# An LSTM with residual on one core: the gates o and f share a PSUM bank and their input matmuls, g is summed from three places a column, and h0 is cut into two float16 parts

### Which function is being tuned?

```python
xW = jnp.einsum('ntd,dg->ntg', x, Wx) + b
c0 = jnp.zeros_like(h0)
def step(carry, xw_t):
    prev_h, prev_c = carry
    a = xw_t + prev_h @ Wh
    i = jax.nn.sigmoid(a[:, :Hdim])
    f = jax.nn.sigmoid(a[:, Hdim:2 * Hdim])
    o = jax.nn.sigmoid(a[:, 2 * Hdim:3 * Hdim])
    g = jnp.tanh(a[:, 3 * Hdim:])
    next_c = f * prev_c + i * g
    next_h = o * jnp.tanh(next_c)
    return ((next_h, next_c), next_h)
_, hs = jax.lax.scan(step, (h0, c0), jnp.swapaxes(xW, 0, 1))
return x + jnp.swapaxes(hs, 0, 1)
```

### Which lines change?

In the steps:

- o moves into the bank of f, as two columns per value of which the second is used; f has two columns per value in place of three, and its scan goes over 8 columns in place of 12. One set of three matmuls puts the input parts of o and f together, after the tanh of o has been read. g keeps three columns.
- TensorE waits for the scan of f ahead of its first matmul of o.
- The tanh of o goes straight into the table that the scan of h's low part multiplies by, and the product that added 1 to it is left out; the scan gets that 1 by another column of its second operand.

Ahead of the first step:

- The halves no longer go into the weights by a product on VectorE, but into the scales of the tanhs.
- h0 is scaled by a power of two and cut into two float16 parts; its gates are products of float16 parts, summed by one scan over all four gates. They were float32 matmuls.
- The low weights come from VectorE (they came from GpSimd), the second group's input sums from ScalarE (from VectorE); GpSimd ends on a small product for the first sums.
- Wh is loaded in two halves, and the rest of x after them.

```diff
-        f_cols, g_cols = (a[:, 0:N * X_PARTS] for a in (f_bank, g_bank))
-        f_sums = f_sum_bank[:, 0:N * X_PARTS]
+        of_cols = of_bank[:, 0:4 * N]
+        o_cols, f_cols = of_cols[:, 0:2 * N], of_cols[:, 2 * N:4 * N]
+        of_inputs = of_cols.rearrange("p (g m b s) -> p m g b s", g=2, m=M, b=B)[:, :, :, :, 1]
+        g_cols = g_bank[:, 0:N * 3]
+        f_sums = f_sum_bank[:, 0:N * 2]
+        tanh_o = low_by[:, :, 1]
...
-            pool.wait_ge(w_hi_done, 2)
-            pool.tensor_tensor(w_lo[:], w_scaled[:], w_hi[:], ALU.subtract).then_inc(w_lo_done, 1)
+            pool.wait_ge(tops_done, 3)
+            pool.wait_ge(cleared, 9)
+            pool.tensor_scalar(first_by[:, :, 2], first_by[:, :, 2], tops[:, 1:2], None, ALU.mult).then_inc(first_by_done, 1)
...
-            def put_one(ps, g, u, start):
+            def put(ps, gates, u, start):
                 for part in range(X_PARTS):
-                    mm = pe.matmul(ps, ident[:], xw_sb[:, :, u // HALF, g:g + 1, u % HALF, part], ...
+                    mm = pe.matmul(ps, ident[:], xw_sb[:, :, u // HALF, gates, u % HALF, part], ...
...
-                pe.wait_ge(f_sum_done, t + 1)
-                put_beside(f_ps, F, u_next, True)
-                pe.wait_ge(g_sum_done, t + 1)
+                if t > 0:
+                    pe.wait_ge(g_sum_done, t)
                 put_beside(g_ps, G, u_next, True)
...
                 pe.wait_ge(cell_in_done, 2 * (t + 1))
-                put_one(i_ps, I, u_next, True)
+                put(i_ps[:, :, 0], I, u_next, True)
                 pe.wait_ge(tanh_o_done, t + 1)
-                put_one(o_ps, O, u_next, True)
-                pe.wait_ge(h_hi_done, 2 * (t + 1))
+                put(of_inputs, slice(O, F + 1), u_next, True)
+                pe.wait_ge(h_hi_done, t + 1)
                 low_weights(f_ps, F)
                 low_weights(g_ps, G)
                 high_part(i_ps, w_hi, I, last=1)
...
                 low_part(i_ps, I).then_inc(i_done, 1)
+
+                pe.wait_ge(f_sum_done, t + 1)
                 high_part(o_ps, w_hi, O)
...
-            for g, ps in ((F, f_ps[:, :, 1]), (G, g_ps[:, :, 1]), (I, i_ps[:, :, 0]), (O, o_ps[:, :, 0])):
-                for m in range(M):
-                    for k in range(M):
-                        pe.matmul(ps[:, m], w_tile(wh_sb, m, g, k), h0_sb[:, k],
-                                  start=(m == 0 and k == 0), stop=False, skip_group_check=True)
+            for g in range(4):
+                both_parts(first_ps[:, g], g, start=(g == 0))
...
+            for chunk in range(C):
+                act.activation(xw_whole[:, 1, :, chunk], chunks_ps[:, chunk, UB:2 * UB].rearrange("p (q n) -> p q n", q=2),
+                               ACT.Identity, bias=bias_sb[:, chunk:chunk + 1], scale=scale_a[:, 0:1]).then_inc(xw_read, 1)
...
+            for k in range(M):
+                dve.wait_ge(w_hi_done, k + 1)
+                dve.scalar_tensor_tensor(out=w_lo[:, k], in0=wh_sb[:, k], scalar=scale_w[:, 0:1], in1=w_hi[:, k],
+                                         op0=ALU.mult, op1=ALU.subtract).then_inc(w_lo_done, 1)
...
-            def open_o(t):
-                dve.wait_ge(tanh_o_done, t + 1)
-                dve.tensor_scalar(low_by[:, :, 2], o_tanh, 1.0, None, ALU.add).then_inc(h_hi_done, 1)
```

More of the change, by code:

```diff
@@ L19 @@
 AHEAD = 2
+BLOCK = 1
 LAG = 2
@@ L86, in lstm_residual @@
         out_sb = sb("out_sb", [P, LAG + T, M, B])
[L88 removed]
+        of_bank = bank("of_ps")
         g_bank = bank("g_ps")
         i_bank = bank("i_ps")
[L91 removed]
+        first_bank = bank("first_ps")
         f_sum_bank = bank("f_sum_ps")
@@ L95, in lstm_residual, with flat @@
         xw_ps = bank("xw_ps")
-        f_cols, g_cols = (a[:, 0:N * X_PARTS] for a in (f_bank, g_bank))
-        f_ps, g_ps = (a.rearrange("p (m b s) -> p m s b", m=M, s=X_PARTS) for a in (f_cols, g_cols))
-        i_ps, o_ps = (a[:, 0:M * B].rearrange("p (m j b) -> p m j b", m=M, j=1) for a in (i_bank, o_bank))
-        f_sums = f_sum_bank[:, 0:N * X_PARTS]
-        f_sum = f_sums[:, 2::X_PARTS]
-        tanh_f = f_sum_bank[:, N * X_PARTS:N * (X_PARTS + 1)]
+        def flat(columns):
+            return columns[:].rearrange("p n e -> p (n e)")
+        of_cols = of_bank[:, 0:4 * N]
+        o_cols, f_cols = of_cols[:, 0:2 * N], of_cols[:, 2 * N:4 * N]
+        of_inputs = of_cols.rearrange("p (g m b s) -> p m g b s", g=2, m=M, b=B)[:, :, :, :, 1]
+        g_cols = g_bank[:, 0:N * 3]
+        o_ps, f_ps, g_ps = (a.rearrange("p (m b s) -> p m s b", m=M, b=B) for a in (o_cols, f_cols, g_cols))
+        o_sum = o_cols[:, 1::2]
+        o_ps = o_ps[:, :, 1:2]
+        i_ps = i_bank[:, 0:N].rearrange("p (m j b) -> p m j b", m=M, j=1)
+        f_sums = f_sum_bank[:, 0:N * 2]
+        f_sum = f_sums[:, 1::2]
+        tanh_f = f_sum_bank[:, N * 2:N * 3]
         scan_out = c_bank[:, 0:N * 3]
         cell = c_bank[:, 2:N * 3:3]
-        tanh_c = tanh_c_bank[:, 0:N]
-        g_sums = tanh_c_bank[:, N:N * (1 + X_PARTS)]
-        g_sum = g_sums[:, 2::X_PARTS]
         scan_by = c_bank[:, N * 3:N * 6]
         scan_i = scan_by[:, 1::3]
+        tanh_c = tanh_c_bank[:, 0:N]
+        g_sums = tanh_c_bank[:, N:N * 4]
+        g_sum = g_sums[:, 2::3]
+        tanh_o = low_by[:, :, 1]
+        first_cols = first_bank[:, 0:4 * N * 3]
+        first_ps = first_cols.rearrange("p (g m b s) -> p g m s b", g=4, m=M, b=B)
+        blocks = [(r, min(r + BLOCK, R)) for r in range(AHEAD, R, BLOCK)]
+        chunks_ps = xw_ps[:, 0:C * AHEAD * UB].rearrange("p (c n) -> p c n", c=C)
         h_low_out = h_all[:, 0:N * 4]
         h_minus = h_all[:, 19:19 + N * 4]
+        h_high_out = h_minus[:, 2::4]
         h_parts = h_all[:].rearrange("p (s x) -> p s x", s=2)[:, :, 3:18:4].rearrange("p s (m b) -> p s m b", m=M)
@@ L132, in lstm_residual @@
         w_last_done = sem("w_last_done")
-        h0_scaled = sem("h0_scaled")
+        h0_high_done = sem("h0_high_done")
+        h0_done = sem("h0_done")
+        first_by_done = sem("first_by_done")
+        first_done = sem("first_done")
+        first_sums_done = sem("first_sums_done")
         cleared = sem("cleared")
@@ L205, in put_beside @@
                 return pe.matmul(ps[:, :, 2], ident[:], x[:, :, 2], start=False, stop=not start, skip_group_check=True)
-            def put_one(ps, g, u, start):
+            def put(ps, gates, u, start):
                 for part in range(X_PARTS):
-                    mm = pe.matmul(ps, ident[:], xw_sb[:, :, u // HALF, g:g + 1, u % HALF, part], start=(start and part == 0),
-                                   stop=(not start and part == X_PARTS - 1), skip_group_check=True)
+                    mm = pe.matmul(ps, ident[:], xw_sb[:, :, u // HALF, gates, u % HALF, part],
+                                   start=(start and part == 0), stop=(not start and part == X_PARTS - 1), skip_group_check=True)
                 return mm
@@ L215, in low_weights, with both_parts @@
                     for m in range(M):
-                        pe.matmul(ps[:, m, 1], w_tile(w_lo, m, g, k), h_parts[:, 1, k],
-                                  start=False, stop=False, skip_group_check=True)
-            def both_parts(ps, g):
+                        mm = pe.matmul(ps[:, m, 1], w_tile(w_lo, m, g, k), h_parts[:, 1, k],
+                                       start=False, stop=False, skip_group_check=True)
+                return mm
+            def both_parts(ps, g, start=False):
                 for k in range(M):
@@ L222, in both_parts @@
                         mm = pe.matmul(ps[:, m, 0:2], w_tile(w_hi, m, g, k), h_parts[:, :, k],
-                                       start=False, stop=(k == M - 1), skip_group_check=True)
+                                       start=(start and k == 0 and m == 0), stop=(k == M - 1), skip_group_check=True)
                 return mm
@@ L237, in low_part, with input_product, step @@
                 return mm
-            def input_product(chunk, k, ts, n):
+            def input_product(out, chunk, k, first, last):
                 m, g = divmod(chunk, 4)
-                return pe.matmul(xw_ps[:, chunk * n * B:(chunk + 1) * n * B], w_tile(wx_sb, m, g, k),
-                                 x_sb[:, ts, k, :], start=(k == 0), stop=(k == KD - 1))
-            def step(r, u, inputs):
+                return pe.matmul(out, w_tile(wx_sb, m, g, k), x_sb[:, LAG + first * U:LAG + last * U, k, :],
+                                 start=(k == 0), stop=(k == KD - 1))
+            def step(r, u):
                 t = r * U + u
@@ L249, in step @@
                     pe.wait_ge(xw_cut, 2 * r + u // HALF + 2)
-                pe.wait_ge(f_sum_done, t + 1)
-                put_beside(f_ps, F, u_next, True)
-                pe.wait_ge(g_sum_done, t + 1)
+                if t > 0:
+                    pe.wait_ge(g_sum_done, t)
                 put_beside(g_ps, G, u_next, True)
[L254 to L261, removed]
```

(133 more changed lines are left out.)

117 lines of the change are left out of this document (45 added, 72 removed).

### Where does the old version spend its time?

The page is one execution under the profiler, slowest core; times in us unless marked ns, Lnnn a source line. Parts: engine busy times, 40 slices in busy tenths (PEclk is TensorE's granted clock), DMA queues, the critical chain, the costliest instruction groups (busy, mean ns, idle before and its releaser), DMA issues.

```text
span 1863.7 us, 123078 instructions
## 1 busy us (share of the span) xinstructions
PE 1848.1 (99%) x53210; PEld 1842.8 (99%) x53210; DVE 1329.0 (71%) x9825; ACT 920.8 (49%) x6645; POOL 5.8 (0%) x8
## 2 busy tenths in 40 slices
PE   8999999999999999999999999999999999999998
PEld 8999999999999999999999999999999999999997
DVE  5777777777777777777777777777777777777776
ACT  3445444555555554455454555444554445544543
POOL 1000000000000000000000000000000000000000
DMA  2000000000000000000000000000000000000000
GB/s 93 4 5 4 4 4 5 4 4 5 4 4 4 4 4 5 4 4 4 4 26 5 4 4 4 4 4 4 5 4 15 5 4 4 4 4 4 5 14 6
DMA packets 2241, 14.17 MB, mean 8 GB/s; under 512 B 416, under 2 KB 672, under 8 KB 1568
## 3 DMA queue, kind: packets, MB, share of 16 engines
q1 hardware_dynamic: 1696, 6.30, 0.9%
HBM read 4.20 MB, written 2.10 MB: 3 GB/s over the span
## 4 chain that ended last, share of the span: by engine, by line
PE 98%; DVE 1%; issue 0%; DMA 0%; ACT 0%; POOLq 0%; SPq 0%; POOL 0%; DVEq 0%
PE xw_ps L241 25%; PE o_ps L229 12%; PE i_ps L229 12%; PE f_ps L216 7%; PE f_ps L222 6%; PE g_ps L222 6%; PE g_ps L216 6%; PE o_ps L235 6%; PE i_ps L235 6%; PE o_ps L209 4%; PE i_ps L209 3%; PE f_ps L204 2%; PE g_ps L204 2%; PE g_ps L205 1%; PE f_ps L205 1%
## 5 line engine op out<-in xcount | busy, mean ns | idle before, releaser
L241 PE MATMUL xw_ps<-x_sb,wx_sb 128*128 128x32 f32 (+1 forms) x2016 | 616.5, 401 | 6.9 <-DVE wx_sb L366 6.9
L241 PEld LDWEIGHTS xw_ps<-x_sb,wx_sb 128*128 128x128 f32 x2016 | 505.9, 312 | 6.9 <-DVE wx_sb L366 6.9
L331 ACT ACTIVATE f_sum_ps<-f_sum_ps 128x4 f32<-128x4 f32 x1024 | 161.8, 158 | 668.6 <-DVE f_sum_ps L469 668.6
L229 PE MATMUL i_ps<-h_all,w_hi 128*128 128x2 f16 x4092 | 393.0, 165 | 0.0
L209 PEld LDWEIGHTS i_ps<-xw_sb,ident 128*128 128x128 bf16 x3072 | 372.9, 174 | 0.0
L469 DVE TENSOR_TENSOR_SCAN f_sum_ps<-sum_by,f_ps 128x12 f32<-128x12 f32 x1024 | 191.8, 187 | 242.2 <-PE f_ps L222 206.3
L229 PEld LDWEIGHTS i_ps<-h_all,w_hi 128*128 128x128 f16 x4092 | 266.2, 104 | 0.0
L491 DVE TENSOR_SCALAR low_by<-tanh_o 128x4 f32<-128x4 f32 x1024 | 176.4, 172 | 125.7
L216 PE MATMUL f_ps<-h_all,w_lo 128*128 128x2 f16 x4092 | 263.0, 169 | 1.9
L478 DVE SCALAR_TENSOR_TENSOR scan_plus<-f_sum_ps,c_half 128x4 f32<-128x4 f32 x1024 | 168.5, 165 | 121.6 <-ACT f_sum_ps L331 0.2
L222 PE MATMUL g_ps<-h_all,w_hi 128*128 128x4 f16 x4092 | 253.4, 168 | 0.0
(11 more groups left out here) (82 smaller groups left out, 4908.9 us busy)
## 6 DMA issues: line engine op xcount, KB each, us to landing
x_sb<-x_p SPq DMA_DIRECT2D x1, 1984.0 KB, 10.3
wx_sb<-w_x SPq DMA_DIRECT2D x1, 1024.0 KB, 5.2
wh_sb<-w_h SPq DMA_DIRECT2D x1, 1024.0 KB, 7.0
out_p<-out_sb SPq DMA_DIRECT2D x1, 1020.0 KB, 4.1
out_p<-out_sb SPq DMA_DIRECT2D x1, 512.0 KB, 2.9
out_p<-out_sb SPq DMA_DIRECT2D x1, 448.0 KB, 2.7
out_p<-out_sb SPq DMA_DIRECT2D x1, 68.0 KB, 1.6
x_sb<-x_p SPq DMA_DIRECT2D x1, 64.0 KB, 4.9
```

Of the source, the lines that this page charges most:

```text
L229: pe.matmul(ps[:, m, 0], w_tile(w, m, g, k), h_parts[:, 1, k], start=False, stop=False, skip_group_check=True)
L241: return pe.matmul(xw_ps[:, chunk * n * B:(chunk + 1) * n * B], w_tile(wx_sb, m, g, k), x_sb[:, ts, k, :], start=(k == 0), stop=(k == KD - 1))
L331: act.activation(tanh_f, f_sum, ACT.Tanh, scale=unscale_reg).then_inc(tanh_f_done, 1)
```

### How fast was the old version?

| | |
|---|---|
| Time, median of 3 runs | 1864.22 us (1864.18 to 1864.9) |
| Profiled execution, its own time | 1865.5 us |
| Its span | 1863.7 us |
| Granted TensorE clock, mean over the span | 1.0 |
| PE / DVE / ACT / POOL busy | 99% / 71% / 49% / 0% |
| Chain that ended last | PE 98%, DVE 1% |

### What was expected?

The prediction took the chain from h's high part to the next one, not matmul count, as the bound. From 1864.2 us it took 4 us for the steps and 3.5 us for the beginning: 1856.7 us, range 1846 to 1870 us.

### What happened to the run time?

The kernel needs nearly the same time, 0.21% more.

The changed kernel takes 1867.94 us (median; 1867.6 to 1868.81) where the kernel before took 1864.12 us beside it: ratio 1.0021, 95% interval 1.0013 to 1.0029. It is slower by 3.8 us, on the side that the prediction gave 0.16. The profiled spans are 1863.7 us before and 1866.4 us after.

What follows compares the result with a forecast made beforehand.

Steps and rivals of the forecast that it cites:

- the side that the prediction gave 0.16: Whole kernel: the outcome of being slower than before, chance 0.16, against 0.70 faster and 0.14 within 0.2%.
- What bounds a step: Each step: the chain between high parts of h sets 1.80 us; the two saved input matmuls lie off it.
- The shorter scan of f: f's scan, 8 columns for 12: 4 to 10 ns less, capped by the tanh of i; 4 ns taken.
- The wait ahead of o: o's first matmul waits for f's scan: o held about 0.03 us, regained by TensorE from two saved matmuls.
- still has room: Cell's tanh at 903.51, behind o's near 903.43: not pushed back, as ScalarE starts tanhs 0.07 us apart at the closest.
- The sum of a step: All steps: 4 ns less in each, times 1023, 4 us less in all.
- The beginning: Ahead of the first step: low-weight wait of 1.78 us and float32 h0 products over 6 us shortened; 3.5 us less.
- The rival named in the prediction: o held 0.06 us pushes the cell's tanh back some 0.02 us a step; near 1877 us; slower had chance 0.16.

Runs made afterwards that it cites:

- the two runs whose cell tanh went back to 158 ns: Changed kernel with o in its own bank, no wait, as many matmuls: 1859.3 us; changed kernel with two matmuls of o left out: 1859.0 us.

### Why was the prediction wrong?

The forecast was 1856.7 us, faster; the kernel took 1867.94 us, slower by 3.8 us than before. The main cause: o now shares f's PSUM bank, so TensorE waits for f's scan ahead of o; o's tanh therefore starts 36 ns later, 77 ns ahead of the cell's tanh in place of 117, and at that distance the cell's tanh, which every step waits for, takes 166 ns in place of 158. That uses up what the shorter scan saves. With o's matmuls shortened by two, bank and wait unchanged, the cell's tanh was back at 158 ns and the step took 1.789 us; on the same chip the changed kernel with nothing but its first product moved to another engine took 1.800 us a step; with the wait put into the kernel before (and two input matmuls taken out, which by themselves changed neither tanh), the cell's tanh rose to 168 ns. Not all of the loss is explained: 8 of the 11 ns between 1.789 and 1.800 us are the tanh's, and 1.789 us plus 8 ns is 1.797 us, level with the kernel before. The last 3 ns, which make it slower rather than level, stay open (see below).

- **What bounds a step: right.** The prediction said that the chain from h's high part round to the next one sets the step, and not TensorE's matmuls. In a late step of the changed kernel TensorE idles 0.20 us, and the step still takes 1.80 us; two matmuls fewer in the kernel before gave a ratio of 0.9999. One reason that it gave was misread. It put the operation that adds 1 to the tanh of o off the chain because the cell's tanh ended later; in the kernel before the cell's tanh ended at 1839.60 us and that operation at 1839.70. It lay off the chain because VectorE started h's high part while it was still running, 32 ns after the cell's tanh with it and without it:

```profile
1839.44 0.16 ACT L344 ACTIVATE tanh_c_ps<-c_ps 128x4 f32<-128x4 f32 x1
...
1839.53 0.17 DVE L491 TENSOR_SCALAR low_by<-tanh_o 128x4 f32<-128x4 f32 x1
...
1839.63 0.17 DVE L496 SCALAR_TENSOR_TENSOR h_all<-tanh_o,tanh_c_ps 128x4 f16<-128x4 f32 x1
```

- **The shorter scan of f: right.** Forecast 4 to 10 ns less, of which 4 would arrive because the tanh of i comes nearly as late; measured 187 to 179 ns, and the cell's scan 3.7 ns earlier, with the tanh of i now its later input.
- **The wait ahead of o: right in size, wrong in what it costs.** o was forecast to be held 0.03 us; its tanh came 0.036 us later. The step that failed was the next one, that the cell's tanh "still has room" because ScalarE starts its tanhs 0.07 us apart at the closest. It does start them so, and the cell's tanh did start on time. But behind o's tanh a tanh that started 72 to 77 ns later took 8 to 10 ns more than one that started 110 ns or more later. So the start was no measure of room. The kernel before showed it: the tanh of i, 73 ns behind that of g, took 171 ns where f's took 158. The distance of the starts isn't the whole of it either: in the kernel before the cell's second tanh starts 70 ns behind its first and takes 173 ns, no more than o's with nothing close ahead (174 ns). The tanhs that lengthened follow one of 175 to 179 ns, this one follows one of 158 ns, and in the changed kernel, behind a first one of 166 ns, it takes 189. That the length of the tanh ahead makes the difference fits these numbers, but no run varied it alone. The Trainium skill, "ScalarE: Activation LUTs", section "What ACT_TABLE_LOAD costs", says that back-to-back ACTIVATEs overlap by about 93 ns. The trace agrees: in the changed kernel the cell's tanh ends 65 ns after o's, which is an overlap of 93 ns of its undisturbed 158 ns, and i's tanh ends 65 to 67 ns after g's. An estimate from that figure and the 177 ns of o's tanh is a pace of 84 ns; a start at 77 ns that costs 8 ns makes 85. The duration that the same place gives, 186 ns plus 0.833 ns an element with immediate operands, is longer than the 158 to 177 ns measured here.
- **The sum of a step.** Cell scan 3.7 ns earlier, cell tanh 7.9 ns longer, 0.8 ns won elsewhere on the way: 3.4 ns more, from 1796.6 to 1800.0 ns. Over the 1022 steps behind the first that is 3.4 us, where 4 us less had been forecast.
- **The beginning: mis-sized, 0.8 us gained in place of 3.5.** The forecast took TensorE's wait of 1.78 us for the low weights, and float32 products of over 6 us, as time to be had. TensorE's matmuls for the first sums indeed ended 2.8 us earlier. But the first sums waited for a 0.34 us product on GpSimd, which began only at 20.76 us, 9.18 us after the all-reduce, and so they started 0.30 us later than before. The prediction counted the work taken from GpSimd and put the new product at nothing, though a standstill after the all-reduce was in the trace of before too (6.25 us). And the wait for the low weights had lain beside the first step: before, the first h came at 22.66 us and TensorE went on at 22.77. What it had cost shows in the step behind it, 2.40 us before and 1.80 us now. The Trainium skill, "GPSIMD Engine Reference", section "2.1 Instruction dispatch", gives about 6 us for the first call to freshly loaded code, without an instruction in the profile. The trace agrees in kind: there is a configuration instruction just after the all-reduce, and the standstill is 6.25 us before and 9.18 us after.
- **The rival named in the prediction** had the place right, o's tanh against the cell's, but asked for a delay of 0.06 us and would have cost 20 ns a step. The real delay of 0.036 us was enough, and it moved not the start of the cell's tanh but its end.

Of the 11.2 us between forecast and measurement the steps make 7.4 us and the beginning 2.7 us; the rest lies between the profiled executions and the medians.

Open is why so many steps take exactly 1800 ns: 997 of 999 in the changed kernel, 484 of 999 in the kernel before, whose other steps took 1789 to 1799 ns. Of the two runs whose cell tanh went back to 158 ns no step took 1800 ns, and their steps fell by 11 ns, 3 more than the tanh gives. The kernel before itself took 1863.5 and 1864.1 us in two comparisons and 1868.7 us in a third; in a run of that third, with two matmuls fewer and the cell's tanh at 158 ns, 991 of 999 steps took 1800 ns. So a short tanh doesn't by itself keep a step below 1800 ns. The changed kernel was not timed in that third comparison, but with its first product moved to VectorE, which delayed the first h by 4.9 us, its steps took 1800 ns there too. By that the 0.2% is a difference where the kernel before is below 1800 ns in half of its steps; where it isn't, an estimate from that run makes the two level. What holds in both comparisons and in the estimate is that the forecast gain is missing.

### What carries over to other kernels?

In a chain of small operations, an operation that only has to be done in time also takes room on its engine: check not only when the next one can start but whether one of the same kind runs close ahead of it, and compare its duration with and without that neighbour. A pair that already runs so close in the trace of before (here the tanhs of g and i) gives the price ahead of the change. Sharing a bank saves matmuls and brings a wait with it; where matmuls are not what the step waits for, that is a bad bargain. Look at the order of GpSimd's kinds of work as a whole, last one and first one included, before an operation is put there or taken away.

### What did the runs show of the hardware that was not expected?

- The cell's tanh of 128x4 took 158 ns when it started 110 ns or more after o's tanh, 166 to 167 ns at 76 to 77 ns, and 168 ns at 72 ns; in the close cases it ended 65 to 66 ns after o's. The tanh of i behind that of g did the same in every run: 73 to 74 ns behind, 169 to 171 ns long, ending 65 to 67 ns after it.
- GpSimd's change from its all-reduce to an elementwise operation cost 6.25 to 9.33 us of standstill. With the elementwise operation at the end of the program taken out, the first select of the program stood still for 10.10 us and the all-reduce for 7.62 us. That looks as if an execution begins with the code that the one ahead of it left behind; this is a guess from the two standstills, and no run shows the state itself.
- Steps of exactly 1800 ns held over nearly all of an execution in kernels with different work in a step, on more than one chip.
